# Four-layer image network on one core: norms and totals of the top-k attention inverted packed, fold moved into the MLP

## Chip, cores and metric

One core of one Trainium2 chip runs the whole network in one launch. The metric is the device time of that launch in microseconds (us); less is better. Runs of the kernel before: 10381.53, 10383.24 and 10385.8 us.

## What is computed

Four images (batch 4, 128 channels, 64 x 64 pixels) go through four layers: a non-local block (L0), a transformer block with attention and an MLP (L1), a wavelet block (L2), and a convolution with an FFT filter (L3). The change touches the end of L1's MLP and two places of L2. Of L2, with N = 1024 positions after halving both sides, 8 heads of 16 channels:

```python
def _l2norm(t):
    return t / jnp.maximum(jnp.linalg.norm(t, axis=-1, keepdims=True), 1e-12)
...
x1, x2, x3, x4 = x[:, :, 0::2, 0::2], x[:, :, 1::2, 0::2], x[:, :, 0::2, 1::2], x[:, :, 1::2, 1::2]
ll = (x1 + x2 + x3 + x4) * 0.5            # the fold
q, k, v = split(conv1x1(ll, qkv_w))       # 8 heads of 16 channels
attn = einsum('bhnd,bhmd->bhnm', _l2norm(q), _l2norm(k)) * scale
# keep the 512 largest of 1024 in each row, softmax over those, times v
ll_out = group_norm(conv1x1(out, proj_w))
# high bands lh, hl, hh: depthwise 3x3, group norm, silu, 1x1, group norm
```

## The kernel before

A loop over the four images runs 17 stages, one after the other. At the end of each stage `stage_end` makes PE, DVE, ACT and POOL meet at one semaphore (`stage_done`), so a stage lasts as long as its slowest engine. Inside a stage every engine has its own program in a fixed order, and semaphores (`wait_ge`, `then_inc`) hold one engine until another has come far enough. Data has 128 partitions; `chunk(t)` is 512 columns, one bank of the matmul memory `PS` (8 banks).

The stages that the change touches, by lines of the kernel before:

- Stage 9, the MLP: per chunk PE makes two hidden halves (L570), ACT applies Gelu (L903), PE makes the output (L577), DVE adds it to `X` (L1279).
- Stage 10, the fold: ACT copies half of `X` to `XH2` (L906), then DVE adds the four quarters of 1024 positions in three additions (L1284, L1285, L1287) into `LL`. PE does nothing.
- Stage 11, the norms: PE makes q and k of all heads (L584, four banks) and v (L587). ACT squares q and k (L910). PE sums the squares over the 16 channels of each head with the block matrix `bd16`, which gives every one of a head's 16 rows the same sum (L594). ACT takes the root (L913). For each of four chunks DVE then takes the larger of norm and 1e-12 (L1296), the reciprocal (L1298) and the product with q or k (L1300, into `QKN`). Stage 12 selects heads from `QKN` by matmul (L607) and does the top-k attention.
- Stage 13: PE spreads the softmax totals over the rows of their heads with `zsel` (L687). DVE inverts the first of four chunks (L1541), makes the high bands from `XHB` (L1546 to L1555, which sets `pad_made`), inverts the other three, multiplies (L1560), and does four of nine taps of a depthwise convolution that DVE shares with PE (L1567, L1569). PE does two sixths of that convolution (L694), then the projection of the attention output (L704, which waits for `o2_divided`), then more convolution. DVE's `bn_stats` (L1576) waits for the projection (`o2_made`).

Of the kernel before, what the change touches and what calls it, by code (L numbers as in the profile page):

```python
# [30 lines left out]
def _columns(table, spec):  # L31
# [17 lines left out]
    ("ident", 128), ("mean", 128), ("g12", 9 * 128), ("g8", 128), ("g4", 128), ("bd16", 128),  # L49
    ("sel", H2 * 96), ("dft", 128), ("idft", 128), ("msel", 128), ("zsel", 128),  # L50
# [35 lines left out]
def build(nc, x, weights, consts, out, nb=B):  # L86
    nc.disable_value_cache = True
    ctx = ExitStack()
    with ctx:
# [63 lines left out]
        XH2 = area(0, 16)  # L153
# [3 lines left out]
        QKN = area(80, 8)  # L157
        VT2 = area(88, 8).rearrange("p (j h o) -> p j h o", j=8, h=H2)
# [4 lines left out]
        SQ2, SD2 = area(100, 8), area(108, 8)  # L163
# [4 lines left out]
        RC2 = area(108, 8).rearrange("p (g n) -> p g n", g=2)  # L168
# [59 lines left out]
        def events(*names):  # L228
# [11 lines left out]
        xh_made, xh2_made = events("xh_made", "xh2_made")  # L240
        n2_made, n2_sq, n2_sum, n2_sd, v2_made = events(
            "n2_made", "n2_sq", "n2_sum", "n2_sd", "v2_made")
# [38 lines left out]
        STAGES = 17  # L281
# [45 lines left out]
        def _(pe):  # L327
# [138 lines left out]
            with pe.Fori(0, nb) as b:  # L466
# [115 lines left out]
                stage_end(pe, b, pe_at)  # L582
# [7 lines left out]
                for j in range(4):  # L590
                    pe.wait_ge(n2_sq, b * 4 + (j + 1))
                    if j >= 2:
                        pe.wait_ge(n2_sd, b * 4 + (j - 1))
                    mm(PS[:, 4 + j % 2, :], k("bd16"), SQ2[:, chunk(j)], start=True, stop=True).then_inc(n2_sum, 1)  # L594
# [91 lines left out]
                for j in range(4):  # L686
                    mm(PS[:, 4 + j, :], k("zsel"), O2[:, j // 2, chunk(j % 2)], start=True, stop=True).then_inc(z2_spread, 1)  # L687
# [99 lines left out]
        def _(act):  # L787
# [49 lines left out]
            with act.Fori(0, nb) as b:  # L837
# [203 lines left out]
        def _(pool):  # L1041
# [9 lines left out]
            with pool.Fori(0, nb) as b:  # L1051
# [36 lines left out]
                for n in range(10, STAGES + 1):  # L1088
                    if n == 11:
# [4 lines left out]
                    if n == 13:  # L1094
# [15 lines left out]
        def _(dve):  # L1110
# [80 lines left out]
            with dve.Fori(0, nb) as b:  # L1191
# [364 lines left out]
                for j in range(1, 4):  # L1556
                    inverse(j)
# [255 lines left out]
```

## Time and profile before

| | |
|---|---|
| median of three runs | 10383.24 us |
| the profiled execution, its own time | 10380.15 us |
| its span (first to last instruction) | 10378.4 us |
| mean granted TensorE clock, share of full speed | 0.854 |
| busy share PE / DVE / ACT / POOL | 73% / 67% / 48% / 33% |
| length of the stage of the fold, image 1 (1699.09 to 1706.58) | 7.49 us |
| length of the stage of the norms, image 1 (1706.58 to 1734.24) | 27.66 us |
| stages 13 of image 1 (2357.98 to 2422.63) | 64.65 us |

The profiled execution is 3.1 us below the median; 1.75 us of its own time lie outside its span. Granted clock 1.00 is 2.4 GHz and 0.50 is 1.2 GHz. The shares are means over all stages, so they do not say what one stage waits for.

### The profile page before, as it was taken

The page shows a single profiled execution, that of the slowest core. Times are in us where ns is not written, and L with a number is a line of the kernel's source. Part 1 is how long each engine was busy: PE and PEld are TensorE (multiplying, and loading weights), DVE is VectorE, ACT ScalarE, POOL GpSimd, SP SyncE. Part 2 cuts the span into 40 slices and gives each one's busy share as a digit, 9 for nine tenths or more (in the row PEclk, how much of TensorE's full clock was granted, in tenths as well). Part 3 has the DMA queues.
Part 4 walks back from the last instruction along what each step waited for, and adds up shares of the span by engine and source line. Part 5 has one row for each costly group of instructions (what it writes and reads, how often), then busy time and mean ns, then how long its engine had stood idle before and what let it go on. Part 6 is the DMA issues. An engine that isn't in the chain of part 4 may idle for free.

```text
span 10378.4 us, 126106 instructions
## 1 busy us (share of the span) xinstructions
PE 7559.5 (73%) x34312; PEld 2213.1 (21%) x34312; DVE 6905.0 (67%) x11997; ACT 4943.5 (48%) x6300; POOL 3407.6 (33%) x1547
## 2 busy tenths in 40 slices
PE   8889995337888999533698899953369889995336
PEld 2222221003222222100322222210032222221003
DVE  5367775885536777588653677758855367775885
ACT  3335554662333555576233355547623335554762
POOL 5635551000463555100046355510005635551000
PEclk9989997668998999766899899976689989997668
DMA  0010000000001000000000000000000000000000
GB/s 24 1 25 1 1 1 0 1 1 8 9 1 25 1 1 1 0 1 1 9 9 3 22 1 1 1 0 1 1 11 6 6 19 1 1 1 0 1 1 9
DMA packets 20434, 53.01 MB, mean 5 GB/s; under 512 B 6305, under 2 KB 6305, under 8 KB 18593
## 3 DMA queue, kind: packets, MB, share of 16 engines
q1 hardware_dynamic: 10656, 33.21, 1.0%
q10 hardware_dynamic: 9216, 12.60, 0.5%
q8 instruction: 318, 5.21, 0.2%
q14 instruction: 244, 1.99, 0.1%
HBM read 12.23 MB, written 8.39 MB: 2 GB/s over the span
## 4 chain that ended last, share of the span: by engine, by line
PE 52%; DVE 18%; issue 15%; ACT 7%; POOL 3%; DVEq 2%; ACTq 2%; DMA 0%; POOLq 0%; SPq 0%; PEldq 0%
PE PS L360 18%; PE PS L381 9%; DVE SM L1131 6%; PE PS L389 6%; POOL ARENA L1061 3%; ACT ARENA L797 2%; PE PS L342 2%; ACT XIN L935 2%; PE PS L352 2%; PE PS L353 2%; DVE XIN L1398 1%; PE PS L772 1%; PE PS L343 1%; DVE ARENA L1405 1%; ACTq L874 1%
## 5 line engine op out<-in xcount | busy, mean ns | idle before, releaser
L1131 DVE TENSOR_REDUCE SM<-PS 128x1 f32<-128x512 f32 x5120 | 3294.3, 684 | 1452.6 <-PE PS L381 872.2
L797 ACT ACTIVATE ARENA<-PS 128x1024 f32<-128x1024 f32 x2560 | 2609.6, 1023 | 2941.3 <-PE PS L389 1819.2
L1085 POOL TENSOR_TENSOR ARENA<-ARENA 128x1024 f32<-128x1024 f32 x896 | 2112.3, 2358 | 2194.8 <-ACT ARENA L797 1734.1
L381 PE MATMUL PS<-ARENA 96*128 96x512 f16 x4096 | 1599.2, 401 | 237.4 <-DVE SM L1131 133.7
L360 PE MATMUL PS<-ARENA 128*32 128x512 f32 (+1 forms) x10240 | 1658.7, 613 | 148.2 <-ACT ARENA L797 138.6
L935 ACT ACTIVATE XIN<-ARENA 128x1024 f16<-128x1024 f32 x1056 | 1197.2, 1136 | 480.9 <-DVE ARENA L1410 404.2
L1061 POOL TENSOR_TENSOR ARENA<-ARENA 128x1024 f32<-128x1024 f32 x480 | 1129.1, 2352 | 832.0 <-ACT ARENA L797 809.2
L389 PE MATMUL PS<-ARENA 98*128 98x512 f16 x4096 | 1233.3, 383 | 9.2 <-ACT ARENA L797 4.9
L1096 POOL MEMSET ARENA<- 128x1156 f32 x12 | 12.3, 1064 | 2591.0 <-DVEq L287 2591.0
L381 PEld LDWEIGHTS PS<-ARENA 96*128 96x128 f16 x4096 | 376.3, 97 | 2054.8 <-DVE SM L1131 1894.2
L360 PE MATMUL PS<-ARENA,SM 128*32 128x512 f32 (+1 forms) x4736 | 647.1, 604 | 13.5 <-POOL ARENA L1061 13.5
L607 PE MATMUL PS<-ARENA,K 128*96 128x512 f32 x256 | 165.0, 807 | 647.5 <-DVE ARENA L1309 573.5
L1335 DVE TENSOR_SCALAR_CACHE_REDUCE ARENA<-ARENA 128x1024 f16<-128x1024 f32 x480 | 582.3, 1275 | 16.7 <-issue 16.7
L389 PEld LDWEIGHTS PS<-ARENA 98*128 98x128 f16 x4096 | 379.9, 99 | 379.5 <-issue 111.7
L634 PE MATMUL PS<-ARENA 98*128 98x512 f16 x512 | 210.1, 544 | 343.3 <-DVE ARENA L1315 204.2
L643 PE MATMUL PS<-ARENA 128*32 128x512 f32 x1024 | 204.6, 885 | 311.9 <-DVE ARENA L1315 309.3
L360 PEld LDWEIGHTS PS<-ARENA 128*32 128x32 f32 (+1 forms) x10240 | 263.9, 113 | 751.5 <-issue 380.3
L352 PE MATMUL PS<-ARENA 128*128 128x512 f16 x1024 | 397.8, 388 | 5.0 <-DVE ARENA L1144 5.0
L353 PE MATMUL PS<-ARENA 66*128 66x512 f16 x1024 | 393.8, 385 | 0.0
L342 PE MATMUL PS<-ARENA 128*128 128x512 f16 x1024 | 348.7, 394 | 52.7 <-DVE SM L1131 27.7
L1315 DVE SCALAR_TENSOR_TENSOR ARENA<-PS,ARENA 128x1024 f32<-128x1024 f32 x256 | 296.7, 1216 | 53.9 <-ACT ARENA L962 51.8
L1398 DVE SCALAR_TENSOR_TENSOR XIN<-ARENA 128x1024 f32<-128x1024 f32 x256 | 324.5, 1273 | 1.5
(266 smaller groups left out, 7604.5 us busy)
## 6 DMA issues: line engine op xcount, KB each, us to landing
ARENA<-XIN SPq DMA_DIRECT2D x192, 64.0 KB, 2.1
ARENA<-XIN ACTq DMA_DIRECT2D x192, 64.0 KB, 2.1
XIN<-x_dram SPq DMA_DIRECT2D x4, 2048.0 KB, 7.9
out_dram<-X SPq DMA_DIRECT2D x4, 2048.0 KB, 8.5
W<-weights_dram SPq DMA_DIRECT2D x1, 2211.5 KB, 7.9
K<-consts_dram SPq DMA_DIRECT2D x1, 1536.0 KB, 11.2
```

The source lines that it names most:

```text
L342: mm(PS[:, first + i, :], QA[:, rows], KA[:, chunk((t + i) % NCH)], start=True, stop=False)
L352: mm(o, KA[:, s * BLK:(s + 1) * BLK], QA[:, cols], start=True, stop=False)
L353: last = mm(o, KB[0:66, s * BLK:(s + 1) * BLK], QB[0:66, cols], start=False, stop=True)
L360: last = mm(PS[rows * i:rows * i + rows, bank, :], lhs, rhs, start=first, stop=last_one)
L381: return mm(PS[:, t % 2, :], QS[h][0:96, bass.ds(col + r * BLK, BLK)], KS[h][0:96, chunk(m)], start=True, stop=True)
L389: last = mm(PS[:, 2 + 2 * (s % 2) + i, :], KS[h][0:98, s * BLK:(s + 1) * BLK], QS[h][0:98, bass.ds(col, CH)], start=True, stop=True)
L797: go(P[s % 4].rearrange("p (i n) -> p i n", i=2), PS[:, 2 + 2 * (s % 2):4 + 2 * (s % 2), :], ACT.Exp, scale=scale).then_inc(L.p_ready, 1)
L935: go(JUNK[2 + counts[0] % 2], SROW[:, t, :], ACT.Sign, bias=point[:, t:t + 1], scale=factor, accum_out=CNT[:, t:t + 1]).then_inc(act_count ...
L1061: nc.gpsimd.tensor_tensor(PSUMS[0], P[0] if s == 1 else PSUMS[0], P[s % 4], ALU.add).then_inc(L0.p_summed, 1)
L1085: nc.gpsimd.tensor_tensor(PSUMS[j % 3], P[2 * j % 4], P[(2 * j + 1) % 4], ALU.add).then_inc(L1.p_summed, 1)
L1131: v.tensor_reduce(MX[:, t // 8, t % 8:t % 8 + 1], PS[:, t % banks, :], AX.X, ALU.max).then_inc(L.tile_free, 1)
L1335: v.tensor_scalar(JUNK[counts[0] % 2], SROW[:, t, :], MID[:, t:t + 1], None, ALU.is_ge, ALU.add, accum_out=CNT[:, t:t + 1]).then_inc(dve_c ...
```

## The change

The fold's stage is gone (`STAGES` 17 to 16). In the MLP, DVE folds each chunk right after it has added it to `X`: row pairs (128x256), column pairs (128x128), and half of it into `LL`. In the norms, the sums of the four chunks of q and k go to four groups of 32 rows of one bank (4 rows for each head), so one root, one maximum and one reciprocal of 128x512 serve all four; four matmuls with 32 rows of contraction spread the inverses to 128 rows, while ACT copies q and k out of `PS` into `QK`, since DVE then multiplies `QK` by what lies in `PS`. The softmax totals are treated alike (`zsel32`, one reciprocal, `spread_totals`), and the product reads the spread totals from `PS` directly. POOL's two memsets keep their stages under new numbers. The table of constants grows by 64 columns.

```diff
@@ PE, end of MLP, norms
                 stage_end(pe, b, pe_at)
-                stage_end(pe, b, pe_at)
...
                 for j in range(4):
                     pe.wait_ge(n2_sq, b * 4 + (j + 1))
-                    if j >= 2:
-                        pe.wait_ge(n2_sd, b * 4 + (j - 1))
-                    mm(PS[:, 4 + j % 2, :], k("bd16"), SQ2[:, chunk(j)], start=True, stop=True).then_inc(n2_sum, 1)
+                    mm(PS[32 * j:32 * j + 32, 4, :], k("hd32"), SQ2[:, chunk(j)], start=True, stop=True).then_inc(n2_sum, 1)
+                pe.wait_ge(n2_inverted, b + 1)
+                for j in range(4):
+                    at = slice(32 * j, 32 * j + 32)
+                    mm(PS[:, 4 + j, :], k("spread_heads")[at, :], RN[at, :], start=True, stop=True).then_inc(n2_spread, 1)
@@ PE, totals
                 for j in range(4):
-                    mm(PS[:, 4 + j, :], k("zsel"), O2[:, j // 2, chunk(j % 2)], start=True, stop=True).then_inc(z2_spread, 1)
+                    last = mm(PS[32 * j:32 * j + 32, 4, :], k("zsel32"), O2[:, j // 2, chunk(j % 2)], start=True, stop=True)
+                last.then_inc(z2_summed, 1)
+                pe.wait_ge(z2_inverted, b + 1)
+                for j in range(4):
+                    at = slice(32 * j, 32 * j + 32)
+                    mm(PS[:, 4 + j, :], k("spread_totals")[at, :], RC2[at, :], start=True, stop=True).then_inc(z2_spread, 1)
@@ ACT
                 stage_end(act, b, act_at)
-                go(XH2, X[:, :], ACT.Copy, scale=0.5).then_inc(xh_made, 1)
-                stage_end(act, b, act_at)
                 for j in range(4):
                     act.wait_ge(n2_made, b * 4 + (j + 1))
                     go(SQ2[:, chunk(j)], PS[:, j, :], ACT.Square).then_inc(n2_sq, 1)
+                act.wait_ge(n2_sum, b * 4 + 4)
+                go(SD2, PS[:, 4, :], ACT.Sqrt).then_inc(n2_sd, 1)
                 for j in range(4):
-                    act.wait_ge(n2_sum, b * 4 + (j + 1))
-                    go(SD2[:, chunk(j)], PS[:, 4 + j % 2, :], ACT.Sqrt).then_inc(n2_sd, 1)
+                    go(QK[:, chunk(j)], PS[:, j, :], ACT.Copy).then_inc(n2_copied, 1)
@@ DVE, MLP and fold
                                            ALU.add, ALU.add).then_inc(f2_free, 1)
-                stage_end(dve, b, dve_at)
-                dve.wait_ge(xh_made, b + 1)
+                    dve.drain()
+                    pairs = X[:, chunk(t)].rearrange("p (y a x) -> p y a x", y=4, a=2)
+                    rows = ROWS2[:, 256 * t:256 * t + 256]
+                    v.tensor_tensor(rows.rearrange("p (y x) -> p y x", y=4), pairs[:, :, 0, :], pairs[:, :, 1, :], ALU.add)
+                    dve.drain()
+                    cols = rows.rearrange("p (x c) -> p x c", c=2)
+                    v.tensor_tensor(SUMS2[:, 128 * t:128 * t + 128], cols[:, :, 0], cols[:, :, 1], ALU.add)
+                    dve.drain()
+                    v.tensor_scalar(LL[:, 128 * t:128 * t + 128], SUMS2[:, 128 * t:128 * t + 128], 0.5, None, ALU.mult)
                 tt = v.tensor_tensor
-                tt(half(E2[:, 0, :]), quarter(XH2, 0, 0), quarter(XH2, 1, 0), ALU.add)
-                tt(half(E2[:, 1, :]), quarter(XH2, 0, 1), quarter(XH2, 1, 1), ALU.add)
-                dve.drain()
-                tt(LL, E2[:, 0, :], E2[:, 1, :], ALU.add)
                 stage_end(dve, b, dve_at)
@@ DVE, norms
+                dve.wait_ge(n2_sd, b + 1)
+                v.tensor_scalar_max(SD2, SD2, 1e-12)
+                dve.drain()
+                v.reciprocal(RN, SD2).then_inc(n2_inverted, 1)
                 for j in range(4):
-                    dve.wait_ge(n2_sd, b * 4 + (j + 1))
-                    v.tensor_scalar_max(SD2[:, chunk(j)], SD2[:, chunk(j)], 1e-12)
-                    dve.drain()
-                    v.reciprocal(SQ2[:, chunk(j)], SD2[:, chunk(j)])
-                    dve.drain()
-                    tt(QKN[:, chunk(j)], PS[:, j, :], SQ2[:, chunk(j)], ALU.mult)
+                    dve.wait_ge(n2_spread, b * 4 + (j + 1))
+                    dve.wait_ge(n2_copied, b * 4 + (j + 1))
+                    tt(QKN[:, chunk(j)], QK[:, chunk(j)], PS[:, 4 + j, :], ALU.mult)
@@ DVE, totals
-                inverse(0)
+                dve.wait_ge(z2_summed, b + 1)
+                v.reciprocal(RC2, PS[:, 4, :]).then_inc(z2_inverted, 1)
                 dve.wait_ge(xh2_made, b + 1)
...
                 tt(inner(2), half(TMPB[3]), half(TMPB[2]), ALU.subtract).then_inc(pad_made, 1)
-                for j in range(1, 4):
-                    inverse(j)
-                dve.drain()
-                for g in range(2):
-                    tt(O2[:, g, :], O2[:, g, :], RC2[:, g, :], ALU.mult)
+                for j in range(4):
+                    dve.wait_ge(z2_spread, b * 4 + (j + 1))
+                    tt(O2[:, j // 2, chunk(j % 2)], O2[:, j // 2, chunk(j % 2)], PS[:, 4 + j, :], ALU.mult)
                 dve.drain().then_inc(o2_divided, 1)
```

What stands on DVE at the end of the MLP, before: the last addition to `X`, the end of the stage, the fold (which waits for ACT's copy), the end of the fold's stage, and the first instruction of the norms.

```order
L1279 SCALAR_TENSOR_TENSOR X<-PS,W,X 128x512 [waits f2_made]
L288 ISA
L1282 REGISTER_ALU [waits stage_done]
L1284 TENSOR_TENSOR ARENA<-ARENA 128x1024 [waits xh_made]
L1285 TENSOR_TENSOR ARENA<-ARENA 128x1024
L1287 TENSOR_TENSOR ARENA<-ARENA 128x1024
L288 ISA
L1289 MEMSET ARENA 128x64x16 [waits stage_done]
```

The same place of the change, on DVE, with its own line numbers (L1287 is now the addition to `X`, L1300 the first instruction of the norms):

```order
L1287 SCALAR_TENSOR_TENSOR X<-PS,W,X 128x512 [waits f2_made]
L1292 TENSOR_TENSOR ARENA<-X 128x256
L1295 TENSOR_TENSOR ARENA<-ARENA 128x128
L1297 TENSOR_SCALAR ARENA<-ARENA 128x128
L291 ISA
L1300 MEMSET ARENA 128x64x16 [waits stage_done]
```

One meeting of the engines is gone, and three short instructions follow every one of the eight additions.

DVE in the norms, before: two of the four rounds of maximum, reciprocal and product.

```order
L1296 TENSOR_SCALAR ARENA<-ARENA 128x512 [waits n2_sd]
L1298 RECIPROCAL ARENA<-ARENA 128x512
L1300 TENSOR_TENSOR ARENA<-PS,ARENA 128x512
L1295 ISA
L1296 TENSOR_SCALAR ARENA<-ARENA 128x512 [waits n2_sd]
L1298 RECIPROCAL ARENA<-ARENA 128x512
L1300 TENSOR_TENSOR ARENA<-PS,ARENA 128x512
```

DVE in the norms of the change, up to the second of four products (L1306 maximum, L1308 reciprocal, L1312 product):

```order
L1306 TENSOR_SCALAR ARENA<-ARENA 128x512 [waits n2_sd]
L1308 RECIPROCAL ARENA<-ARENA 128x512
L1310 ISA
L1311 ISA [waits n2_spread]
L1312 TENSOR_TENSOR ARENA<-ARENA,PS 128x512 [waits n2_copied]
L1310 ISA
L1311 ISA [waits n2_spread]
L1312 TENSOR_TENSOR ARENA<-ARENA,PS 128x512 [waits n2_copied]
```

Three rounds of maximum and reciprocal are gone; the products now wait for PE's spreads and ACT's copies.

PE at the start of stage 13, before (L687 totals, L694 convolution):

```order
L687 MATMUL PS<-ARENA,K 128x512 [waits stage_done]
L687 MATMUL PS<-ARENA,K 128x512 x3
L690 ISA
L694 MATMUL PS<-ARENA,DG 128x512 [waits pad_made]
L694 MATMUL PS<-ARENA,DG 128x512 x8
```

PE at that place in the change (L691 totals in 32 rows, L696 spreads, L703 convolution):

```order
L691 MATMUL PS<-ARENA,K 32x512 [waits stage_done]
L691 MATMUL PS<-ARENA,K 32x512 x3
L693 REGISTER_ALU
L696 MATMUL PS<-ARENA,K 128x512 [waits z2_inverted]
L696 MATMUL PS<-ARENA,K 128x512 x3
L699 ISA
L703 MATMUL PS<-ARENA,DG 128x512 [waits pad_made]
```

The convolution now stands behind a wait for DVE's reciprocal and four more matmuls.

## Rows read from the trace of the kernel before

**Rows 1.** Chain that ended last, 1690 to 1740 us: start, us, engine, tile, line.

```profile
1699.09 3.62 ACT ARENA L906
...
1706.58 5.52 PE PS L584 x8
...
1716.01 3.35 DVE ARENA L1298
...
1734.25 6.17 PE PS L607 x10
```

**Rows 2.** Timeline at the MLP's end: start, us, engine, line, operation, [idle before <-releaser].

```profile
1694.53 3.60 PE L577 MATMUL PS<-ARENA,W 128*128 128x512 f32 x8
...
1696.45 0.75 DVE L1279 SCALAR_TENSOR_TENSOR X<-PS,W,X 128x512 f32<-128x512 f32 x1 [2.68 <-PE PS L577]
...
1698.17 0.75 DVE L1279 SCALAR_TENSOR_TENSOR X<-PS,W,X 128x512 f32<-128x512 f32 x1 [0.97 <-PE PS L577]
```

**Rows 3.** Groups of DVE by form: count | busy us, mean ns | idle before.

```profile
L1357 DVE TENSOR_SCALAR ARENA<-ARENA 128x16 f32<-128x16 f32 x80 | 14.0, 175 | 6.1
...
L1300 DVE TENSOR_TENSOR ARENA<-PS,ARENA 128x512 f32<-128x512 f32 x16 | 11.1, 692 | 1.2
...
L1296 DVE TENSOR_SCALAR ARENA<-ARENA 128x512 f32<-128x512 f32 x16 | 6.6, 416 | 0.0
...
L1428 DVE TENSOR_TENSOR ARENA<-ARENA 128x144 f32<-128x144 f32 x16 | 4.8, 301 | 0.0
```

**Rows 4.** Timeline in the norms, image 1.

```profile
1713.72 3.69 PE L594 MATMUL PS<-ARENA,K 128*128 128x512 f32 x8
...
1714.78 0.60 ACT L913 ACTIVATE ARENA<-PS 128x512 f32<-128x512 f32 x1 [0.75 <-PE PS L594]
...
1715.52 0.41 DVE L1296 TENSOR_SCALAR ARENA<-ARENA 128x512 f32<-128x512 f32 x1
```

**Rows 5.** Timeline where four groups of PE's rows or columns work, and who waits.

```profile
1653.71 2.09 PE L519 MATMUL PS<-ARENA,SM 1*128 1x512 f32 x8 [4.34 <-DVE ARENA L1235]
1655.82 1.28 DVE L1240 TENSOR_TENSOR ARENA<-ARENA,PS 128x512 f32<-128x512 f32 x2 [2.16 <-PE PS L519]
...
2353.02 1.07 PE L643 MATMUL PS<-ARENA 128*32 128x512 f32 x8 [1.86 <-DVE ARENA L1315]
2354.24 2.41 ACT L928 ACTIVATE ARENA<-PS 32x512 f32<-32x512 f32 x4 [2.75 <-PE PS L643]
```

**Rows 6.** Windows: busy us (count) of PE, PEld, DVE, ACT, POOL, then granted clock.

```profile
1698.00:1706.50 8.50, 0.13 (x1) 0.00 (x0) 4.34 (x4) 3.62 (x1) 0.00 (x0) 0.82 0.00 0
1706.50:1708.50 2.00, 1.92 (x3) 0.92 (x4) 0.91 (x1) 0.00 (x0) 1.91 (x3) 0.50 0.00 0
...
1653.70:1654.70 1.00, 0.99 (x4) 0.51 (x8) 0.00 (x0) 0.00 (x0) 0.00 (x0) 0.50 0.00 0
...
1616.60:1618.70 2.10, 1.98 (x4) 0.68 (x4) 1.84 (x5) 0.00 (x0) 0.00 (x0) 1.00 0.01 4
```

**Rows 7.** Timeline of PE before that last window.

```profile
1616.66 1.98 PE L560 MATMUL PS<-ARENA,W 128*128 128x512 f32 x4 [2.53 <-POOLq L287]
```

**Rows 8.** Chain that ended last, stage 13 of image 1.

```profile
2357.98 2.06 PE PS L687 x2
...
2363.43 1.23 DVE ARENA L1546
...
2369.49 17.20 PE PS L694 x36
```

**Rows 9.** Timeline of DVE in stage 13 of image 1.

```profile
2371.62 9.77 DVE L1541 RECIPROCAL ARENA<-PS 128x512 f32<-128x512 f32 x3
...
2388.95 0.70 DVE L1576 BATCH_NORM_STATS2 SM<-PS 128x6 f32<-128x512 f32 x1 [0.15 <-issue]
2390.16 0.70 DVE L1576 BATCH_NORM_STATS2 SM<-PS 128x6 f32<-128x512 f32 x1 [0.51 <-PE PS L704]
```

**Rows 10.** Group of DVE: the counting pass of the search for the cut.

```profile
L1335 DVE TENSOR_SCALAR_CACHE_REDUCE ARENA<-ARENA 128x1024 f16<-128x1024 f32 x480 | 582.3, 1275 | 16.7 <-issue 16.7
```

More of the change, by code:

```diff
@@ L48 @@
 C_TOTAL = _columns(CCOLS, [
-    ("ident", 128), ("mean", 128), ("g12", 9 * 128), ("g8", 128), ("g4", 128), ("bd16", 128),
-    ("sel", H2 * 96), ("dft", 128), ("idft", 128), ("msel", 128), ("zsel", 128),
+    ("ident", 128), ("mean", 128), ("g12", 9 * 128), ("g8", 128), ("g4", 128), ("hd32", 32), ("spread_heads", 128),
+    ("sel", H2 * 96), ("dft", 128), ("idft", 128), ("msel", 128), ("zsel32", 32), ("spread_totals", 128),
 ])
@@ L150, in build @@
         ONES = SM[:, 128:256]
-        XH2 = area(0, 16)
+        ROWS2 = area(20, 8)
+        SUMS2 = area(40, 4)
         SROW = area(0, 64).rearrange("p (t n) -> p t n", t=16)
@@ L157, in build @@
         QKN = area(80, 8)
+        QK = area(112, 8)
         VT2 = area(88, 8).rearrange("p (j h o) -> p j h o", j=8, h=H2)
@@ L162, in build @@
         P2 = [area(108 + 4 * i, 4) for i in range(4)]
-        SQ2, SD2 = area(100, 8), area(108, 8)
+        SQ2, SD2, RN = area(100, 8), area(108, 2), area(110, 2)
         JUNK = [area(124 + 2 * i, 2, FP16) for i in range(2)] + [XIN[:, 512 * i:512 * i + 512].bitcast(FP16) for i in range(2)]
@@ L167, in build @@
         MK = [XIN[:, 1024 * i:1024 * i + 1024] for i in range(1, 4)]
-        RC2 = area(108, 8).rearrange("p (g n) -> p g n", g=2)
+        RC2 = area(108, 2)
         PADN = (S2 + 2) * (S2 + 2)
@@ L239, in build @@
         f1_made, f1_done, f2_made, f2_free = events("f1_made", "f1_done", "f2_made", "f2_free")
-        xh_made, xh2_made = events("xh_made", "xh2_made")
-        n2_made, n2_sq, n2_sum, n2_sd, v2_made = events(
-            "n2_made", "n2_sq", "n2_sum", "n2_sd", "v2_made")
+        (xh2_made,) = events("xh2_made")
+        n2_made, n2_sq, n2_sum, n2_sd, v2_made, n2_inverted, n2_spread, n2_copied = events(
+            "n2_made", "n2_sq", "n2_sum", "n2_sd", "v2_made", "n2_inverted", "n2_spread", "n2_copied")
+        z2_summed, z2_inverted = events("z2_summed", "z2_inverted")
         s2_made, s2_head, s2_free = events("s2_made", "s2_head", "s2_free")
@@ L280, in build @@
         block = ctx.enter_context(nc.Block())
-        STAGES = 17
+        STAGES = 16
         def stage_end(eng, b, at):
@@ L1088, in _ @@
                 for n in range(10, STAGES + 1):
-                    if n == 11:
+                    if n == 10:
                         for m in range(2):
@@ L1093, in _ @@
                         pool.drain()
-                    if n == 13:
+                    if n == 12:
                         for g in range(3):
@@ L1537, in stat @@
                     return BST[:, i * 6 * n:(i + 1) * 6 * n].rearrange("p (c six) -> p c six", six=6)
-                def inverse(j):
-                    dve.wait_ge(z2_spread, b * 4 + (j + 1))
-                    v.reciprocal(RC2[:, j // 2, chunk(j % 2)], PS[:, 4 + j, :])
-                inverse(0)
+                dve.wait_ge(z2_summed, b + 1)
+                v.reciprocal(RC2, PS[:, 4, :]).then_inc(z2_inverted, 1)
                 dve.wait_ge(xh2_made, b + 1)
@@ L1699, in _packed_constants @@
     put("g4", (i[:, None] // 4 == i[None, :] // 4) / 4.0)
-    put("bd16", (i[:, None] // D2 == i[None, :] // D2) * 1.0)
+    j = np.arange(32)
+    put("hd32", (i[:, None] // D2 == j[None, :] // 4) * 1.0)
+    put("spread_heads", (i[:, None] % 32 == 4 * (i[None, :] // D2)) * 1.0)
     sel = np.zeros((128, H2, 96))
@@ L1732, in _packed_constants @@
     put("dft", dft)
-    zsel = np.zeros((128, 128))
-    for h in range(4):
-        zsel[h * SLOT + D2, h * SLOT:(h + 1) * SLOT] = 1
-    put("zsel", zsel)
+    put("zsel32", (i[:, None] == SLOT * (j[None, :] // 8) + D2) * 1.0)
+    put("spread_totals", (i[:, None] % 32 == 8 * (i[None, :] // SLOT)) * 1.0)
     put("idft", dft.T)
```

## The prediction, made before the result was known

> **What bounds the kernel now.** I read the chain of work that ended last first, because the kernel is a row of stages at whose ends all engines meet, and shares of the whole span say nothing about one of them. Four images repeat the same stages, so what one image saves counts four times.
>
> Around the MLP's end and the norms the chain [rows 1] goes: the last addition to X, ACT's copy at 1699.09 (3.62 us), the fold on DVE, then q and k on PE at 1706.58, then DVE's reciprocals from 1716.01 on, and the next stage's matmul at 1734.25. The fold's stage thus costs 1706.58 - 1699.09 = 7.49 us in which PE has nothing to do, and the norms 27.67 us, of which the four rounds on DVE take from 1715.52 [rows 4] to the end. Both stages lie wholly on the chain.
>
> Stage 13 is different. There the chain [rows 8] leaves DVE at 2369.49, when the first high band is ready, and runs on PE: 36 matmuls of convolution, 17.20 us, and the projection right behind them. DVE's three late reciprocals (9.77 us) and products run beside that [rows 9]. DVE comes to its bn_stats at 2388.95 and waits 0.51 us for PE at the second one.
>
> **The fold.** Removed are the stage's 7.49 us. Added are, for each of eight chunks, an addition of 128x256, one of 128x128, a scaling of 128x128 and three drains. The trace has no such sizes; I take them between neighbours [rows 3]. Additions: 301 ns at 144 columns and 692 at 512 make 1.06 ns a column, so 0.42 us at 256 and 0.28 at 128. Scaling: 175 ns at 16 and 416 at 512 make 0.23 us at 128. A dependent instruction starts about 0.08 us after its predecessor's end (maximum at 1715.52 for 0.41 us [rows 4], reciprocal at 1716.01 [rows 1]). The sum is 0.42 + 0.28 + 0.23 + 3 x 0.08 = 1.17 us a chunk. If the two views of strided columns cost more, I allow twice the busy time, 2.1 us; less than the three instructions' fixed part, about 0.5 us, it can't be.
>
> DVE sits idle 2.68 us before an addition in the steady part of the MLP [rows 2], so 1.17 us (or 2.1) hides there for the first chunks. Without that cover, the seven earlier folds would cost 8.2 us an image. At the end the cover thins: the last two additions start 1.72 us apart, at 1696.45 and 1698.17, and 0.75 + 1.17 = 1.92 is more than that. The last addition then starts about 0.2 us late, and its own fold lies open: 1698.17 + 0.2 + 0.75 + 1.17 + 0.17 (end of the last instruction to the next stage's first, 1698.92 to 1699.09 [rows 2, 1]) gives 1700.5 in place of 1706.58. **Saved: 6.1 us an image** (5.0 to 6.7 by the bounds of the fold).
>
> A rule speaks against cutting the fold up: the Trainium skill, "VectorE: DVE Perf Modes", section on the TRN2 errata, says that each instruction on SBUF data pays a fixed extra price and advises tiles of at least 512 elements. The trace shows such a price (175 ns for 16 columns [rows 3]). By the rule alone DVE's work grows, from three large additions to 8 x 1.17 = 9.4 us; the sum above charges it only where DVE has no idle time to give.
>
> **PE's clock at the norms.** Before, PE stood still for 8.5 us and the granted clock over that gap was 0.82, so it fell to 0.50 late in it; the first matmuls of q and k ran at 0.50 [rows 6]. Eight matmuls took 5.52 us [rows 1] where eight at the high clock take 3.60 [rows 2]. After, PE pauses only from about 1698.1 to 1700.5, 2.4 us. The nearest row is a pause of 2.53 us after which four matmuls ran at 1.00 [rows 6, 7]. So I take the high clock: 5.52 - 3.60 = 1.92 us more, with nothing as the other bound.
>
> **The norms.** I count from the stage's first matmul, with the low clock's times and then take 1.92 off. The sums started at 1713.72 [rows 4], 7.14 us in. Four sums in four groups of columns: eight such matmuls last 1.07 us and their reader starts 1.22 us after them [rows 5], so the root starts at 8.36 and, at 0.60 us [rows 4], ends at 8.96. DVE has its v copies behind it by then, since its maximum started at 1715.52 [rows 4], 8.94 in. Maximum at 9.1, reciprocal at 9.6, which lasts 3.35 [rows 1]; PE's spreads start at about 13.0. They are four matmuls (eight instructions) in four groups of rows. The layer norm's spreads are the nearest: eight in 2.09 us at clock 0.50 [rows 5, 6], and DVE's product 2.11 us after their start. Those have one row of contraction, these have 32; that the row groups work side by side is what carries over. First product at 15.1, four at a pitch of 0.6 and 0.69 for the last make 17.6, and 0.18 of meeting 17.8. With the high clock for q and k: 15.9. Before it was 27.67. **Saved: 11.8 us an image**, 9.9 at the low clock. ACT's four copies of q and k, 4 x 0.60 = 2.4 us after the root, hide behind reciprocal and spread, 5.5 us; without that cover they would cost up to 2.4. If the clock were high at the spreads too, they would take about 0.9 us less; the pause before them is about 4.9 us, so I take the low one.
>
> **Stage 13.** The first reciprocal stays where it was, ahead of the high bands; it now waits for all four small sums instead of one full one. Two matmul instructions took 2.06 us before the first one could start [rows 8]; eight in four groups of columns should take about the same, 0.1 to 0.3 more. Its end is still followed at once by the first of the high bands at 2363.43 [rows 8]. The four spreads run from 2363.5 to about 2365.7, ahead of the convolution at 2369.49, though they stand before it in PE's queue. On DVE three reciprocals leave (9.77 us [rows 9]) and the products, of the same 2048 columns, keep about their price; it is some 9.6 us earlier at the taps. But nothing behind it moves. The projection is queued on PE behind 36 matmuls, and those start with the high bands. DVE will arrive at its bn_stats near 2379 and wait some 9 us. **Saved: nothing**, bounds minus 0.8 (a longer spell at the low clock for the convolution) and nothing.
>
> **Sum.** 6.1 + 11.8 + 0 = 17.9 us an image, 71.6 us in four. The larger table of constants adds about 0.1 us at the start. The profiled execution's own time, 10380.15 us, would become 10308.6; the median of the runs shown is 3.1 us above that execution, so I predict 10383.2 - 71.5 = 10311.7, **10312 us**.
>
> **The rivals.**
> - PE is at the low clock at q and k after all. For it: it was low at each of these stage starts before. Against: the pause is a quarter of the one before and [rows 6, 7]. Time: 4 x 1.92 more, 10319 us.
> - The groups of 32 rows or columns do not work side by side. Spreads: eight instructions at 0.855 us (1.2 GHz, 512 columns twice) make 6.8 us; the last product then ends about 3 us later. Sums: eight at 0.43 us (3.60 / 8 [rows 2], less its tail) make 3.4 in place of 1.1. Together 5.4 us an image: 10334 us. Against: [rows 5].
> - Stage 13 gives DVE's 9.6 us too: 38 us more, 10274 us. It would need the projection to come earlier, which PE's order forbids.
> - Slower: the search for the cut falls back. If a row's count stays off after five steps, DVE runs 26 bisections of 16 passes over 1024 scores. Each pass is a counting pass of 1.275 us [rows 10], so one fallback costs 26 x 16 x 1.275 = 530 us or more. The trace has no instruction of that loop (line 1452). The inverse norms now pass through one more matmul; if that rounds them, counts can change. One fallback in any of 16 searches makes it about 10842 us. Fold and sums add the same numbers in the same order, so only the spread could do it.
> - The gains are eaten by something the trace does not show: about 10383.
>
> **Chances.** Forecast 0.68; low clock 0.18; side by side fails 0.05; stage 13 gains 0.03; fallback 0.02; eaten 0.02; the rest, 0.02, lies between forecast and no change. The range is 10302 to 10327: the forecast with the fold's bounds (4 x 1.1 = 4 us up, 2 down), spreads at the high clock (4 down), stage 13's 0.8 (3 up), 2 to 4 us of scatter between runs, and the low clock's 8. Less than 0.2%, 21 us, could hardly be told from no change by a measurement of this kernel. Faster than that: 0.96; within it 0.02; slower 0.02.
>
> **What the profile will show.** The last addition to X is followed by three short DVE instructions and q and k start some 2.3 us after it; the clock there is 1.00. One reciprocal in the norms, and the stage lasts near 16 us. In stage 13 DVE waits about 9 us for PE at the first bn_stats, and the convolution starts no earlier against the stage's start. A norms stage near 18 us means the low clock; one above 19 means that groups wait for each other; a stage 12 longer than the 623.7 us from 1734.25 to 2357.98 [rows 1, 8] means a fallback.

## The result, and the profile after

The changed kernel takes 10315.6 us (median of four runs, 10307.0 to 10320.2) against 10384.5 for the kernel before: a ratio of 0.993, 95% interval [0.9918, 0.9942]. The forecast was 10312 us. The profiled execution took 10307.0 us, 73.2 less than the one of before, where the sum of the prediction had 71.6.

The total hides how the parts fell. The table gives the length of each stage, from its first matmul to the first one of the next stage, read from PE's timelines of both traces; stages keep the numbers of the kernel before. Saved is before minus after, for images 1 to 4.

| stage (first PE line before, after) | before | after | saved, images 1 to 4 | predicted |
|---|---|---|---|---|
| MLP with fold (570, 573) | 37.7 to 39.2 | 31.4 to 32.3 | 7.06, 6.26, 6.88, 6.13 | 6.1 |
| norms (584, 586) | 27.3 to 28.1 | 15.99 | 11.67, 11.27, 12.06, 11.66 | 11.8 |
| top-k attention (607, 611) | 623.3 to 624.1 | 620.2 to 621.1 | 3.51, 3.10, 2.92, 2.58 | 0 |
| stage 13 of the kernel before (687, 691) | 64.65 | 64.60 | 0.05, 0.06, 0.06, 0.07 | 0 |
| pointwise product (715, 724) | 43.47 | 43.80 | -0.33, -0.33, -0.35, -0.33 | 0 |
| mixer of the third layer (L3), first part (740, 749) | 26.57 | 28.82 | -2.25, -2.24, -2.26, -2.25 | 0 |

Over four images the rows give 26.3, 46.7, 12.1, 0.2, -1.3 and -9.0 us; all other stages together lose 1.9. Fold and norms came close to the forecast (6.6 and 11.7 us an image on average). Two stages that the change does not touch moved by +12.1 and -9.0 us, and nearly cancel.

**Fold and norms.** From the timeline of the changed kernel, image 1 (start, duration, engine, line, tiles, count, and in brackets the idle time before):

```profile
1697.49 0.43 DVE L1292 TENSOR_TENSOR ARENA<-X 128x256 f32<-128x256 f32 x1
1697.99 0.29 DVE L1295 TENSOR_TENSOR ARENA<-ARENA 128x128 f32<-128x128 f32 x1
1698.36 0.23 DVE L1297 TENSOR_SCALAR ARENA<-ARENA 128x128 f32<-128x128 f32 x1
1698.50 0.74 DVE L1287 SCALAR_TENSOR_TENSOR X<-PS,W,X 128x512 f32<-128x512 f32 x1
...
1700.21 0.23 DVE L1297 TENSOR_SCALAR ARENA<-ARENA 128x128 f32<-128x128 f32 x1
1700.61 3.67 PE L586 MATMUL PS<-ARENA,W 128*128 128x512 f32 x8 [2.28 <-DVEq L290]
1705.99 1.06 PE L594 MATMUL PS<-ARENA,K 128*32 128x512 f32 x8
1707.20 0.60 ACT L919 ACTIVATE ARENA<-PS 128x512 f32<-128x512 f32 x1 [0.99 <-PE PS L594]
1708.33 3.35 DVE L1308 RECIPROCAL ARENA<-ARENA 128x512 f32<-128x512 f32 x1
1711.74 2.09 PE L598 MATMUL PS<-ARENA,K 32*128 32x512 f32 x8 [4.68 <-DVE ARENA L1308]
1713.95 2.48 DVE L1312 TENSOR_TENSOR ARENA<-ARENA,PS 128x512 f32<-128x512 f32 x4 [2.26 <-PE PS L598]
1716.60 8.69 PE L611 MATMUL PS<-ARENA,K 128*96 128x512 f32 x16 [2.77 <-POOLq L290]
```

One chunk's fold takes from 1697.49 to 1698.59, 1.10 us. From the start of the last addition to X to q and k there are 2.11 us, where [rows 1, 2] had 8.41: 6.3 saved. PE rests 2.28 us, and its eight matmuls of q and k last 3.67 us where [rows 1] had 5.52. From there one round of sums, one root, one reciprocal and one round of spreads follow each other, and the next stage starts 15.99 us after the first matmul of q and k.

**Stage 13.** The same view of the changed kernel, image 1, where [rows 8, 9] showed before:

```profile
2338.82 3.36 DVE L1552 RECIPROCAL ARENA<-PS 128x512 f32<-128x512 f32 x1 [2.18 <-PE PS L691]
2342.23 2.09 PE L696 MATMUL PS<-ARENA,K 32*128 32x512 f32 x8 [3.47 <-DVE ARENA L1552]
2348.27 17.21 PE L703 MATMUL PS<-ARENA,DG 128*128 128x512 f32 x36 [3.95 <-DVE ARENA L1562]
...
2365.32 3.60 PE L713 MATMUL PS<-ARENA,W 128*128 128x512 f32 x8
2367.24 0.70 DVE L1583 BATCH_NORM_STATS2 SM<-PS 128x6 f32<-128x512 f32 x1 [9.38 <-PE PS L713]
```

DVE's three late reciprocals are gone, and DVE now waits 9.38 us for the projection, which still stands behind 36 matmuls. The stage starts at 2336.83, so the convolution begins 11.44 us into it; before it was 2369.49 - 2357.98 = 11.51.

**What moved without being touched.** In the second round of the top-k attention, PE computes scores in short bursts. The windows of the changed kernel have, at the place where the two traces first part by more than a microsecond (columns: stretch, length, busy us and count of PE, PEld, DVE, ACT, POOL, granted clock, DMA share, GB/s):

```profile
2065.00:2071.00 6.00, 1.55 (x11) 0.21 (x10) 5.36 (x20) 5.83 (x10) 0.00 (x0) 1.00 0.00 0
```

and the kernel before, at the same place of its program:

```profile
2083.00:2089.00 6.00, 3.09 (x12) 0.33 (x10) 5.36 (x22) 4.43 (x6) 0.00 (x0) 0.77 0.00 0
```

ACT is busy 5.83 us of 6 in the one, 4.43 in the other. In the kernel before, one ACT instruction there waits for PE:

```profile
2086.21 1.02 ACT L962 ACTIVATE ARENA<-PS 128x1024 f32<-128x1024 f32 x1 [1.57 <-PE PS L634]
```

and in the changed kernel the same one hardly does:

```profile
2066.67 1.02 ACT L970 ACTIVATE ARENA<-PS 128x1024 f32<-128x1024 f32 x1 [0.17 <-PE PS L638]
```

In the mixer it is the other way round. Five to six us after the stage's first matmul the changed kernel runs the transform's first product at 0.50, 2.07 us where the kernel before took 1.12. The changed kernel's window and matmul:

```profile
2510.70:2512.70 2.00, 2.00 (x4) 0.96 (x5) 0.43 (x2) 0.00 (x0) 0.00 (x0) 0.50 0.03 8
...
2510.53 2.07 PE L764 MATMUL PS<-ARENA,K 128*128 128x512 f32 x2 [1.01 <-DVE ARENA L1643]
```

The kernel before:

```profile
2529.50:2531.50 2.00, 0.51 (x4) 0.32 (x3) 1.87 (x4) 0.00 (x0) 0.61 (x1) 1.00 0.00 0
...
2531.32 1.12 PE L755 MATMUL PS<-ARENA,K 128*128 128x512 f32 x2 [1.49 <-DVE ARENA L1636]
```

The theory to be tested: fold and norms save what their own stages show; totals save nothing because PE's order holds the projection back; and the rest is TensorE's clock, whose level in a stage answers to what PE did in the stages ahead. The rival for the rest: it belongs to the one execution, or to other engines.

### The profile page after: what moved, and what is told of

Same layout as the page of the kernel before. It is cut to its first block, busy times and chain, and to the rows that moved or that the text cites. A ratio compares the mean times of both kernels' runs of the same rounds, so it can differ in the third digit from the quotient of the medians.

```text
span 10305.2 us, 126310 instructions
## 1 busy us (share of the span) xinstructions
PE 7538.6 (73%) x34376; PEld 2204.5 (21%) x34376; DVE 6837.3 (66%) x12053; ACT 4930.1 (48%) x6300; POOL 3407.6 (33%) x1547
## 4 chain that ended last, share of the span: by engine, by line
PE 52%; DVE 18%; issue 15%; ACT 7%; POOL 3%; DVEq 2%; ACTq 2%; DMA 0%; POOLq 0%; SPq 0%; PEldq 0%
PE PS L363 18%; PE PS L384 9%; DVE SM L1139 6%; PE PS L392 6%; POOL ARENA L1069 3%; ACT ARENA L806 2%; PE PS L345 2%; ACT XIN L943 2%; PE PS L355 2%; PE PS L356 2%; DVE XIN L1410 1%; PE PS L781 1%; PE PS L346 1%; DVE ARENA L1417 1%; ACTq L883 1%
```

## The experiments

The kernel before was run beside all of them (medians 10383.8 to 10386.6). Stage lengths are read as in the table above.

| kernel | median us | ratio to before, interval |
|---|---|---|
| changed kernel again | 10324.9 | 0.9942 [0.9928, 0.9956] |
| fold alone | 10343.1 | 0.9965 [0.9952, 0.9979] |
| norms alone | 10333.3 | 0.9949 [0.9935, 0.9962] |
| totals alone | 10385.3 | 0.9998 [0.9989, 1.0007] |
| before, PE busy in the fold | 10386.0 | 0.9999 [0.999, 1.0008] |
| fold behind the MLP | 10333.8 | 0.9949 [0.9935, 0.9962] |
| early projection | 10281.3 | 0.9897 [0.9882, 0.9912] |
| PE busy ahead of the mixer | 10303.9 | 0.9919 [0.9905, 0.9932] |
| PE busy in the norms | 10328.2 | 0.9939 [0.9925, 0.9953] |
| early projection, PE busy at two rests | 10272.0 | 0.9887 [0.9872, 0.9903] |
| change without totals | 10317.4 | 0.9933 [0.9918, 0.9947] |
| before with early projection | 10385.1 | 1.0 [0.9991, 1.0009] |

**The changed kernel a second time** (no edit).

> The changed kernel once more, unaltered, for a second trace. Theory A: the 3 us an image that the top-k attention gained and the 2.25 us that the first part of the third layer lost belong to the program, because the changed stages leave TensorE's clock at another level where those stages start; the second trace then has 620 us and 28.8 us again in all four images. Rival B: they belong to the one execution; the second trace then has the top-k attention near 623.7 us, or the third layer's part near 26.6 us, in some or all images, and the time lies a few us off 10315. Fold and norms are 6.6 and 11.7 us shorter than before in either case.

The second trace has the top-k attention at 621.1 us and the mixer at 28.79 in all four images, and the norms at 16.0. So both shifts belong to the program. What differs most between the executions is the attention of the transformer layer, L1 (its q, k and v included): 1109.2 us in image 1 of this trace, 1101.4 in the first one. In this trace the granted clock falls in the middle of that stage:

```profile
873.00:878.00 5.00, 4.04 (x14) 0.90 (x15) 3.05 (x6) 2.41 (x3) 2.64 (x2) 0.61 0.00 0
878.00:883.00 5.00, 5.00 (x16) 0.96 (x15) 3.02 (x5) 1.02 (x1) 2.06 (x1) 0.50 0.00 0
883.00:888.00 5.00, 5.00 (x27) 1.23 (x27) 3.32 (x5) 3.08 (x3) 2.36 (x2) 0.86 0.01 3
```

In the first trace of the same kernel it stays up:

```profile
873.00:878.00 5.00, 3.20 (x17) 0.86 (x16) 4.02 (x6) 3.26 (x4) 2.82 (x2) 1.00 0.00 0
878.00:883.00 5.00, 4.24 (x26) 1.10 (x25) 4.39 (x7) 2.61 (x3) 2.76 (x2) 1.00 0.00 0
```

Over all traces this stage lay between 1097.5 and 1113.1 us an image. Over four images it makes 11.6 of the 17.9 us by which the two traces of this kernel differ (spans 10305.2 and 10323.1), and that is why stage lengths, not single totals, decide below.

**The fold alone.**

Against the kernel before:

```diff
-                go(XH2, X[:, :], ACT.Copy, scale=0.5).then_inc(xh_made, 1)
-                stage_end(act, b, act_at)
...
+                    v.tensor_tensor(rows.rearrange("p (y x) -> p y x", y=4), pairs[:, :, 0, :], pairs[:, :, 1, :], ALU.add)
...
+                    v.tensor_tensor(SUMS2[:, 128 * t:128 * t + 128], cols[:, :, 0], cols[:, :, 1], ALU.add)
...
+                    v.tensor_scalar(LL[:, 128 * t:128 * t + 128], SUMS2[:, 128 * t:128 * t + 128], 0.5, None, ALU.mult)
```

> The kernel before with the fold inside the MLP and nothing else of the change. Theory: the fold saves 6.6 us an image and the high clock at q and k another 1.9 us inside the norms, 8.5 us x 4 = 34 us, near 10350 us. Rival: the clock at q and k has another cause than the short pause, and the norms stay at 27.67 us; 26 us, near 10358 us.

Measured: 41 us faster. MLP with fold saves 5.45, 6.16, 7.58, 6.18 us; the norms save 0.52 in image 1 and 1.80 to 2.60 in the others; the top-k attention 2.2 to 3.4, which the expectation lacked; the mixer stays at 26.57. Image 1 is the instructive one. PE rested 2.28 us there as in the other three, and ran q and k in 5.37 us. Its windows, the rest and the first two us of q and k:

```profile
1699.70:1702.00 2.30, 0.07 (x1) 0.00 (x0) 1.85 (x6) 0.00 (x0) 0.00 (x0) 1.00 0.01 4
1702.00:1704.00 2.00, 1.95 (x3) 0.96 (x4) 0.91 (x1) 0.25 (x1) 1.94 (x3) 0.61 0.00 0
```

and image 2 of the same execution:

```profile
4278.30:4280.60 2.30, 0.06 (x1) 0.00 (x0) 1.85 (x6) 0.00 (x0) 0.00 (x0) 1.00 0.01 4
4280.60:4282.60 2.00, 1.96 (x5) 1.03 (x6) 0.91 (x1) 0.60 (x1) 1.95 (x3) 1.00 0.00 0
```

In image 1 the clock fell only when PE was at work again. Of 32 images with the chunked fold (this kernel, the changed one twice, and five kernels below) 27 were through q and k in 3.67 us and 5 in 5.37, all after a rest of 2.28 or 2.29 us. The rest alone does not decide it. What separates the five shows one stage earlier: the MLP lasted 33.0 to 33.1 us in them and 31.4 to 32.3 in the other 27, as the low clock at its start held on longer (from 4.4 to 6.0 us into the MLP the granted clock was 0.50 in image 1 here and 1.00 in image 2). What sets that is open.

**The norms alone.**

Against the kernel before:

```diff
-                    v.reciprocal(SQ2[:, chunk(j)], SD2[:, chunk(j)])
...
-                    tt(QKN[:, chunk(j)], PS[:, j, :], SQ2[:, chunk(j)], ALU.mult)
+                v.reciprocal(RN, SD2).then_inc(n2_inverted, 1)
...
+                    tt(QKN[:, chunk(j)], QK[:, chunk(j)], PS[:, 4 + j, :], ALU.mult)
```

> The kernel before with the packed norms and nothing else; the fold stays a stage of its own with PE at rest for 8.5 us. Theory: q and k run at the low clock, 5.5 us, and the norms take 27.67 - 9.9 = 17.8 us; 39 us in all, near 10345 us. Rival: the packed form itself brings the clock; then 16.0 us, 47 us in all, near 10337 us.

The norms save 9.82, 10.34, 10.19 and 9.81 us, and last 17.8 to 17.9 in three images: the theory's 9.9 at the low clock. The median is 50 us lower, not 39, because the top-k attention gives 2.1 to 4.1 us an image here too. So the 11.67 of the full change are the packed form and 1.85 for the clock.

**The totals alone.**

Against the kernel before:

```diff
-                for j in range(1, 4):
-                    inverse(j)
+                v.reciprocal(RC2, PS[:, 4, :]).then_inc(z2_inverted, 1)
```

> The kernel before with the packed totals of stage 13 and nothing else. Theory: DVE loses 9.8 us of reciprocals and waits as much more for the projection, which stands behind 36 matmuls on PE; the stage stays at 64.6 us and the time at 10384 us, within 3. Rival: DVE is what the stage waits for, and it gives 9.6 us an image; 38 us, near 10346 us.

No change, as the theory said: stage 13 lasts 64.6 us in all images. The top-k attention keeps 623.3 to 623.8 and the mixer 26.57.

**The kernel before with PE at work in the fold's stage.**

```diff
+                for j in range(7):
+                    mm(PS[:, 6, :], k("mean"), X[:, chunk(j)], start=True, stop=True)
                 stage_end(pe, b, pe_at)
```

> The kernel before, in which PE computes seven matmuls that nobody reads during the fold's stage (they leave out nothing). Theory: the low clock at q and k is PE's rest in the fold's stage; kept at work, it runs the eight matmuls of q and k in 3.67 us in place of 5.52 and the norms last 25.8 us in place of 27.67: 7.4 us over four images. If the top-k attention's two lengths (623.7 us, or 620 to 621) also come from what the clock did ahead of it, it may fall to the shorter one, 10 to 14 us more: 10376 or 10364 us. Rival: the rest has nothing to do with it, q and k stay at 5.5 us, 10384 us.

The seven matmuls do what they should. PE's rows:

```profile
1700.85 6.25 PE L582 MATMUL PS<-X,K 128*128 128x512 f32 x14 [0.98 <-POOLq L287]
1708.32 3.67 PE L585 MATMUL PS<-ARENA,W 128*128 128x512 f32 x8 [1.22 <-DVEq L287]
```

q and k go down from 5.52 to 3.67 us, and the norms from 27.67 to 25.82. But the total does not move, since the top-k attention goes up to 625.5 to 626.3 us: 8.1 us lost for 7.3 gained. Part of the loss stands in its first 20 us, here:

```profile
1734.10:1754.10 20.00, 18.04 (x48) 5.79 (x48) 12.95 (x21) 12.58 (x23) 0.00 (x0) 0.85 0.00 1
```

and in the kernel before:

```profile
1734.25:1754.25 20.00, 16.92 (x48) 5.38 (x48) 14.27 (x23) 13.16 (x24) 0.00 (x0) 0.92 0.00 0
```

The low spell at q and k is gone, but a second one follows in both traces, during the norms. In the kernel before the granted clock is 0.50 from 1720.7 to 1737.5, until 3.3 us into the top-k attention; here from 1719.7 to 1740.0, until 5.9 us into it (5.2 in image 2). The norms are over sooner under this spell, so more of the top-k attention's matmuls run at 0.50. Neither theory nor rival had this.

**The fold behind the MLP, in three large pieces.**

Against the changed kernel, behind its loop in place of within:

```diff
-                    v.tensor_tensor(rows.rearrange("p (y x) -> p y x", y=4), pairs[:, :, 0, :], pairs[:, :, 1, :], ALU.add)
...
+                v.tensor_tensor(ROWS2.rearrange("p (y x) -> p y x", y=S2), pairs[:, :, 0, :], pairs[:, :, 1, :], ALU.add)
...
+                v.tensor_tensor(SUMS2, cols[:, :, 0], cols[:, :, 1], ALU.add)
...
+                v.tensor_scalar(LL, SUMS2, 0.5, None, ALU.mult)
```

> The changed kernel with the fold on DVE behind the MLP's last addition, in three large instructions (2048, 1024 and 1024 columns) in place of 24 small ones. Theory: what counts is the cover, not the size of the pieces. In the chunk version about 1.2 us of fold lie open; by 1.06 ns a column the large ones take 2.2, 1.1 and 0.8 us, all open, so q and k start 2.9 us later, in a rest of PE of some 5 us, and perhaps at the low clock (1.85 us more): 12 to 19 us slower than the changed kernel, near 10330 us. Rival: small pieces pay their fixed price on the path and the large form is as fast or faster, 10315 us or less.

```profile
1713.62 2.29 DVE L1291 TENSOR_TENSOR ARENA<-X 128x2048 f32<-128x2048 f32 x1
1715.98 1.23 DVE L1294 TENSOR_TENSOR ARENA<-ARENA 128x1024 f32<-128x1024 f32 x1
1717.30 0.69 DVE L1296 TENSOR_SCALAR ARENA<-ARENA 128x1024 f32<-128x1024 f32 x1
1718.17 1.19 PE L586 MATMUL PS<-ARENA,W 128*128 128x512 f32 x1 [5.44 <-DVEq L290]
```

The theory holds: some 3.2 us more in the MLP (35.4 us, against 32.3 in images 3 and 4 of the changed kernel), 1.6 more in the norms, where q and k fell to the low clock after a rest of 5.44 us, and in all 13.5 us more than the median of the nine runs of the changed kernel, 10320.2. The Trainium skill, "VectorE: DVE Perf Modes", section on the TRN2 errata, advises large tiles for the fixed price of each instruction. The rows agree about the price: the large pieces take 2.29 + 1.23 + 0.69 = 4.21 us, the small ones 8 x (0.43 + 0.29 + 0.23) = 7.6. By the price alone the large form would win 3.4 us an image. It loses, because seven eighths of the 7.6 lie in DVE's idle time: in the changed kernel DVE still waits 1.47 us for PE before the additions of the steady part. Stage 13 took 66.1 us in this kernel, and the mixer 26.57.

**The early projection**, in the changed kernel.

```diff
                 convolve(0, 0)
-                convolve(0, 1)
                 pe.wait_ge(o2_divided, b + 1)
...
-                convolve(1, 0)
+                convolve(0, 1)
                 group_sums(0, 1, "g4")
+                convolve(1, 0)
                 convolve(1, 1)
```

> The changed kernel with the projection of stage 13 behind the first convolution in place of behind two, and the group sums of the projection behind the second. Theory: the change left DVE 9 us of waiting there, because PE's order holds the projection back; taken earlier, DVE fills the wait with bn_stats and taps, and the stage ends with PE's last matmul plus 2 us: 3.5 us an image, 14 us, near 10305 us. Rival: the stage is bound by PE's matmuls and what follows them whatever their order, and it stays at 64.6 us: 10318 us.

Stage 13 falls to 57.60 us in all images, 7.0 less and twice the expected gain: 28 us of the 39 by which this kernel lies below the changed one (no stage that the edit touches shows the rest, and runs of the changed kernel alone lie between 10307.0 and 10338.7 us). DVE waits 1.64 us where it waited 9.38, and the last sums of the stage are the second half of the gain: in this kernel

```profile
2363.45 0.70 DVE L1583 BATCH_NORM_STATS2 SM<-PS 128x6 f32<-128x512 f32 x1 [1.64 <-PE PS L712]
...
2390.28 2.17 PE L687 MATMUL PS<-SM,K 128*128 128x2 f32 x18 [1.76 <-DVE SM L1527]
```

and in the changed kernel

```profile
2391.52 4.00 PE L687 MATMUL PS<-SM,K 128*128 128x2 f32 x18 [6.92 <-DVE SM L1527]
```

Against their stages' starts (2340.77 and 2336.83) the sums begin 49.5 and 54.7 us in, 5.2 earlier; and they run at the high clock after a rest of 1.8 us in place of 6.9, 1.8 us shorter. The expectation had only PE's order and not the DVE work behind PE's end.

**The early projection in the kernel before** (the same edit, with the four totals as they were).

> The kernel before with the projection of stage 13 behind the first convolution, its totals as they were. Theory: the early projection pays only because the packed totals free DVE first. With four totals DVE ends its products 26.0 us into the stage, while PE is through the first convolution at 20.9: PE then stands still for 5 us, and the stage lasts 64 to 68 us: 10382 to 10397 us. Rival: the order on PE alone makes the 7 us, and the stage falls to 57.6 us here too: near 10356 us.

```profile
2383.36 6.49 PE L703 MATMUL PS<-ARENA,W 128*128 128x512 f32 x8 [4.95 <-DVEq L1561]
```

PE stands still 4.95 us for DVE's products and runs the projection at the low clock; the stage lasts 66.33 us and the time stays (the feed-forward part gave back 1.6 to 2.4 us an image). So it takes both: the packed totals free DVE, the early projection uses it. Each alone gives nothing, together 28 us in stage 13.

**The change without its totals** (the kernel before with fold and norms).

> The kernel before with fold and packed norms, and with its own four totals in stage 13: the change without its third part. Theory: the third part moves DVE's work away but gains nothing, and it takes part in what lowers the clock at the start of the third layer's mixer; without it stage 13 lasts 64.65 us and the mixer's first part 26.57 us in place of 28.8: 9 us less than the changed kernel, near 10309 us. Rival: the mixer's 2.25 us come with fold and norms together; it stays at 28.8 us and the time near 10318 us.

The rival holds: the mixer takes 28.8 us in all images, and the time is that of the changed kernel. Stage 13 is at 64.64.

**PE at work ahead of the mixer**, in the changed kernel.

```diff
                 group_sums(4, 1, "g4")
+                for j in range(5):
+                    mm(PS[:, 6, :], k("mean"), k("g12")[:, 0:512], start=True, stop=True)
                 stage_end(pe, b, pe_at)
```

> The changed kernel with five matmuls that nobody reads on PE behind the feed-forward part, in the 9.2 us in which it rests ahead of the third layer's mixer. Theory: that stage lost 2.25 us to the low clock at its start, which a busy PE avoids: 28.8 us go to 26.6 or less, 9 us in four images or some more, near 10308 us. Rival: the stage's 2.25 us come from elsewhere (ACT, DVE or a transfer); it stays at 28.8 us, 10318 us.

Missed: 28.23 us, 0.58 gained of 2.25. PE's rows and windows in the mixer:

```profile
2512.24 1.13 PE L766 MATMUL PS<-ARENA,K 128*128 128x512 f32 x2 [2.74 <-DVE ARENA L1645]
...
2514.68 1.91 PE L766 MATMUL PS<-ARENA,K 128*128 128x512 f32 x2
...
2510.50:2512.50 2.00, 0.26 (x1) 0.26 (x2) 1.87 (x4) 0.00 (x0) 0.00 (x0) 1.00 0.00 0
2512.50:2514.50 2.00, 2.00 (x10) 1.52 (x10) 0.98 (x2) 0.00 (x0) 0.00 (x0) 0.74 0.00 0
2514.50:2516.50 2.00, 2.00 (x5) 0.97 (x5) 0.69 (x1) 0.00 (x0) 0.61 (x1) 0.50 0.00 0
```

The start now runs at 1.00, but there PE waits for DVE anyway: the first product begins 5.79 us into the stage here as in the kernel before and the changed one. Then the clock falls, and the second product takes 1.91 us. That the stage's length goes with the clock is borne out (0.50 until 10.4 us into the stage in the changed kernel, here only from 7.0 to 10.4, in the kernel before until 4.0); that a busy PE ahead of the stage cures it is not. The median is 16 us below that of the changed kernel's nine runs, which 4 x 0.58 us cannot be. In its trace L1's attention took 1097.5 to 1099.2 us in all images, so the 16 us may be that stage's scatter; whether the edit has a part in it stays open.

**PE at work in the norms**, in the changed kernel.

```diff
+                for j in range(3):
+                    mm(PS[:, 5, :], k("mean"), k("g12")[:, 0:512], start=True, stop=True)
                 pe.wait_ge(n2_inverted, b + 1)
```

> The changed kernel with three matmuls that nobody reads on PE in the norms, in the 4.7 us in which it waits for the one reciprocal. Theory: the level of PE's clock is carried on into the top-k attention, whose length answers to it; with nothing else altered, the spreads take 1.1 us in place of 2.1 (norms 15.0 us) and the top-k attention leaves 621.1 us for another of its lengths (620 to 626 us have been seen): the total may go either way, 10300 to 10340 us. Rival: the top-k attention stays at 621.1 us in all images, and the kernel gains the norms' 4 us and no more.

```profile
1705.33 2.84 PE L596 MATMUL PS<-K 128*128 128x512 f32 x6
1710.08 1.14 PE L600 MATMUL PS<-ARENA,K 32*128 32x512 f32 x8 [1.91 <-DVE ARENA L1310]
```

The spreads take 1.14 us in place of 2.09, and the norms 15.05 in three images (16.74 in the one with q and k at the low clock). The top-k attention is at 622.0, 621.2, 621.3 and 621.2 us: the rival, but for image 1. The median, 10328 us, shows nothing of the 1 us an image; the five runs lay between 10299.5 and 10331.9.

**The early projection with PE at work in two rests** (two matmuls ahead of the first convolution, three ahead of the pointwise product, otherwise as in the early projection).

> The changed kernel with the early projection, and matmuls that nobody reads on PE in two of its rests: two ahead of the first convolution (3.9 us) and three ahead of the pointwise product (5.9 us). Theory: behind both rests PE is what the stage waits for, and runs its first 4 to 5 us at the low clock; kept at work it gains 1.8 us in stage 13 (57.6 to 55.8) and 2.4 us in the pointwise stage (43.8 to 41.4), 17 us in four images over the early projection alone, near 10265 us. Rival: the gain is given back where the clock falls later, as it was with q and k in the kernel before: near 10281 us.

```profile
2360.10 3.76 PE L709 MATMUL PS<-K 128*128 128x512 f32 x4
2364.11 8.00 PE L703 MATMUL PS<-ARENA,DG 128*128 128x512 f32 x18 [0.26 <-DVE ARENA L1566]
```

The convolution runs at the high clock, 8.00 us where it took 9.48 with the early projection alone. A little under half of the hope came in these two stages: stage 13 at 57.5 us in two images, where the last sums fell back to the low clock (3.53 us), and at 56.1 in the other two, where they did not (2.17); the pointwise stage at 42.5 to 42.9 in place of 43.8. The feed-forward part, 59.6 with the early projection alone, fell to 57.6 in two images and rose to 60.0 in two. The mixer went back to 26.57 us by itself, and the top-k attention of images 3 and 4 up to 622.3. It is the fastest kernel here, 10272.0 us, 0.9887 [0.9872, 0.9903] of the kernel before, but its interval overlaps that of the early projection alone, so its lead of 9 us is not settled.

## Why the prediction was right, and where it was not

- **The fold.** Right. 1.17 us a chunk was forecast, 1.10 measured; 6.1 us an image, and 6.3 on the chain of image 1 (6.6 on average over the four images, by the stage's length). The fold alone gave 5.5 to 7.6 an image, the spread being the clock at the MLP's own start, in both kernels. That cover decides and not the size of the pieces, the fold behind the MLP shows.
- **PE's clock at q and k.** Right for all eight images of the two traces of the changed kernel, but as a rule it was too simple. After the same rest q and k ran at the low clock in five of 32 images, and these could be told by the MLP ahead, not by the rest. The rival at 0.18 is not another outcome of the kernel but something that an image falls into now and then, for 1.7 us.
- **The norms.** Right, 11.8 against 11.67. Step by step, counted from the first matmul of q and k: sums at 5.2 forecast and 5.38 measured, reciprocal at 7.7 and 7.72, spreads at 11.1 and 11.13, first product at 13.2 and 13.34, end at 15.9 and 15.99. The groups of 32 rows work side by side at 32 rows of contraction as at one: eight spreads in 2.09 us, in either case. The norms alone show the price at the low clock, 9.8 to 10.3 us, where 9.9 was said.
- **Stage 13.** Right: nothing, with DVE's wait at 9.38 us where some 9 were said. The totals alone confirm it, and the early projection shows that the prediction's reason was the true one: PE's order held the gain back, and with another order it comes.
- **The sum.** Here a step failed. It counted three stages and took all others as unmoved. The top-k attention gave 12.1 us more and the mixer took 9.0 back, the pointwise product 1.3. These were not small against the terms, and it is luck that they nearly cancel; with the fold alone or the norms alone, the same way of counting missed by 6.6 and 11.5 us, both on one side. The prediction named the length of the top-k attention only as a sign of a fallback of the search. No image of any trace shows one: all lay between 619.9 and 626.3 us, where a single fallback was worth 530.
- **What is shown of the cause, and what is open.** Shown: both shifts repeat in a second execution; the granted clock differs at the places shown where the time does; the totals alone bring neither, fold alone or norms alone bring the top-k attention's, and only fold and norms together the mixer's; a busy PE in the fold's stage takes the low clock from q and k, and leaves more of the top-k attention under the next low spell. Open: why the clock stays low so far into the mixer in just these combinations. It is not the level at q and k, as images with q and k at the low clock had 28.8 us too, nor the rest right ahead of the stage, as PE at work there did not cure it. And the fold behind the MLP, and the last kernel with PE at work in two rests, came back to 26.57 us.

## What to carry to other kernels

Cost the stages that a change touches from their own rows, but when it shortens a rest of PE or moves the work before one, give the later stages a term of their own for the clock, some us each way (here up to 3.5 us a stage), and read their lengths one by one in the trace after: a total that fits can be two errors. Work that is taken off an engine which then only waits is not wasted; look at what holds the other engine back, since its order may be all that is left to change (7.0 us an image here, nothing from either part alone). And many small instructions cost next to nothing where the engine waits for its input anyway: here 21 of the 24 did, and only the last three lay open.

## What the runs showed of the hardware

- TensorE's clock can fall after PE has taken up work again, not only while it rests: in image 1 of the fold alone it was 1.00 through a rest of 2.3 us and 0.61 over the first 2 us of work behind it. What was won at one place by keeping PE at work was lost at the next (7.3 us against 8.1), where a low spell that both traces have then covered more of the matmuls.
- In L1's attention the clock went from 1.00 to 0.50 and back within some 10 us in one execution, and not in another of the same kernel. With 1097.5 to 1113.1 us an image over all traces, this one stage scatters more than either unforeseen shift (3.5 and 2.25 us an image at most).
- Matmuls of 32 rows or columns in four groups side by side: four sums into 32 columns each in 1.06 us, four spreads from 32 rows each in 2.09 us at the low clock and 1.14 after a busy PE.
